# Three of four LayerNorm groups made in the block before, their z kept in the local layer's input buffer, and the first local weights loaded in the second KAN block

## What was changed

`NextNorm` makes the statistics and z of groups 0 to 2 for the following block; that block makes only group 3 (`FIRST = 3`). It is used in the first KAN (for the projections) and in the scan (for the second KAN). z is now a view of `inner`, the input buffer of the local layer, with a slot for each of the 4 groups, so it has no reuse wait. In the KANs `weigh` and `residual` move by one lag. The first local weights are loaded in the second KAN (2 pieces of 128 x 512 for each of the 4 groups) and no longer in the scan (1 piece in each of 8 steps). In the projections GpSimd's bias additions move ahead, and the tables and zeros follow them.

```diff
+class NextNorm:
+    GROUPS = NG - 1
+    def stats(self, dve, n, p):
+        if n < self.GROUPS:
+            ln_stats(self.nc, dve, self.ln, self.s, self.x, n, p)
+    def scale(self, pool, n, p):
+        if n < self.GROUPS:
+            ln_scale(self.nc, pool, self.ln, self.s, self.consts, n, p)
+    def apply(self, dve, n, p):
+        if n < self.GROUPS:
+            ln_apply(self.nc, dve, self.ln, self.s, self.x, self.z, n, p, self.z_next)
...
 # token_wise_kan
-        z = sb("kan_z", [P, 2, G, D])
+        following = NextNorm(nc, sb, S, x, z, consts) if inner is None else None
+        load = W.attention(S, 0, NG) if W else NoLoad()
+        FIRST = 0 if arrived else NextNorm.GROUPS
...
                 def normalise(n, p):
-                    wait_reuse(dve, z_turned, n, 2)
-                    ln_apply(nc, dve, ln, stats, x, z, n, p, z_ready)
+                    if n >= FIRST:
+                        ln_apply(nc, dve, ln, stats, x, z, n, p, z_ready, FIRST)
...
-                pipeline(NG, 2, [(0, statistics), (0, prepare), (1, normalise), (2, out_bias), (3, weigh), (4, residual)] +
-                         ([(5, enter_stats)] if enter else []))(dve)
+                pipeline(NG, 2, [(0, statistics), (0, prepare), (1, normalise), (2, out_bias), (4, weigh)] +
+                         ([(5, residual), (6, enter_stats)] if enter else
+                          [(6, following_z), (5, residual), (5, following_stats)]))(dve)
...
+                pipeline(NG, 2, [(2, turned), (3, relus(0, HID)), (3, lambda n, p: load.high(act, n)), (2, cut_bias)] +
+                         ([(7, enter_inner)] if enter else []))(act)
...
 # decay_memory: GpSimd, then VectorE
-                    pipeline(NG, 2, [(0, lambda n, p: ln_scale(nc, pool, ln, stats, consts, n, p)), (0, zeros), (1, tables),
-                                     (2, add_biases)])(pool)
+                    scale(FIRST, FIRST % 2)
+                    pipeline(NG, 2, [(1, tables), (1, zeros), (0, add_biases)])(pool)
...
-                                     (2, cut_z), (1, normalise), (1, cut_proj), (1, decays), (0, lambda n, p: ln_stats(nc, dve, ln, stats, x, n, p))])(dve)
+                    statistics(FIRST, FIRST % 2)
+                    cut_proj(0, 0)
+                    cut_z(0, 0)
+                    normalise(FIRST, FIRST % 2)
+                    decays(0, 0)
+                    pipeline(NG, 2, [(2, ranks(0)), (1, turn_qk(0)), (2, ranks(1)), (1, turn_qk(1)),
+                                     (2, ranks(2)), (1, turn_qk(2)), (2, ranks(3)), (1, turn_qk(3)),
+                                     (0, lambda n, p: cut_z(n, p) if after_first(n) else None)])(dve)
...
 # memory_scan: GpSimd, ScalarE, VectorE
-        load = W.attention(S, 0, TILES // 2)
-                         lambda n: load.low_on_pool(pool, n - 4))(pool)
+                                    (6, once_in_group(following_scale))])(pool)
-                         lambda n: load.high(act, n - 3))(act)
                 pipeline(TILES, 2, [(0, part_q), (0, set_factor), (4, once_in_two(add_out)), (1, take_own), (1, make_states),
-                                    (4, once_in_two(out_stats)), (5, once_in_two(centre)), (5, once_in_two(add_ln))])(dve)
+                                    (4, once_in_two(out_stats)), (5, once_in_two(centre)), (7, once_in_group(following_z)),
+                                    (5, once_in_two(add_ln)), (6, once_in_group(following_stats))])(dve)
```

More of the change, by code:

```diff
@@ L127, in __init__, with ln_stats @@
             S(f"{name}_{x}") for x in ("parts", "mean_var", "var_eps", "rstd"))
-def ln_stats(nc, dve, b, s, x, n, p):
+def ln_stats(nc, dve, b, s, x, n, p, first=0):
     for j in range(b.g):
@@ L134, in ln_stats @@
         nc.vector.bn_stats(b.parts[:, p, j, :], x[:, at:at + D]).then_inc(s.parts, 1)
-    dve.wait_ge(s.parts, n * b.g + b.g)
+    dve.wait_ge(s.parts, (n - first) * b.g + b.g)
     for j in range(b.g):
@@ L146, in ln_scale, with ln_apply, __init__ @@
     nc.gpsimd.tensor_tensor(b.rstd[:, p, 0:g], b.var_eps[:, p, 0:g], consts[:, 0, 0:g], ALU.pow).then_inc(s.rstd, 1)
-def ln_apply(nc, dve, b, s, x, z, n, p, z_ready, slot=None):
-    dve.wait_ge(s.rstd, n + 1)
+def ln_apply(nc, dve, b, s, x, z, n, p, z_ready, first=0):
+    dve.wait_ge(s.rstd, n - first + 1)
     for j in range(b.g):
         at = (n * b.g + j) * D
-        nc.vector.tensor_scalar(z[:, p if slot is None else slot, j, :], x[:, at:at + D], b.mean_var[:, p, j, 0:1],
+        nc.vector.tensor_scalar(z[:, n, j, :], x[:, at:at + D], b.mean_var[:, p, j, 0:1],
                                 b.rstd[:, p, j:j + 1], ALU.subtract, ALU.mult).then_inc(z_ready, 1)
+class NextNorm:
+    GROUPS = NG - 1
+    def __init__(self, nc, sb, S, x, z, consts):
+        self.nc, self.x, self.z, self.consts = nc, x, z, consts
+        self.ln, self.s, self.z_next = LnBuffers(sb, "next"), LnSems(S, "next_ln"), S("z_next")
+    def stats(self, dve, n, p):
[7 more added lines that the diff above has]
+            ln_apply(self.nc, dve, self.ln, self.s, self.x, self.z, n, p, self.z_next)
 class KanWeights:
@@ L224, in _ @@
                     prefetch(sp)
+                for n in range(NG):
+                    load.issue(sp, n)
             @block.gpsimd
@@ L234, in _, with scale @@
                     nc.gpsimd.memset(kan.b2_rows[:, :], 1.0).then_inc(cleared, 1)
-                pipeline(NG, 2, [(0, lambda n, p: ln_scale(nc, pool, ln, stats, consts, n, p))] +
-                         ([(6, lambda n, p: enter.scale(pool, n, p))] if enter else []))(pool)
+                def scale(n, p):
+                    if n >= FIRST:
+                        ln_scale(nc, pool, ln, stats, consts, n - FIRST, p)
+                pipeline(NG, 2, [(0, scale), (4, lambda n, p: load.low_on_pool(pool, n))] + ([(6, lambda n, p: enter.scale(pool, n, p))] if enter else
+                                                [(6, lambda n, p: following.scale(pool, n, p))]))(pool)
             @block.vector
@@ L293, in statistics @@
                         dve.wait_ge(arrived[n], 16)
-                    ln_stats(nc, dve, ln, stats, x, n, p)
+                    if n >= FIRST:
+                        ln_stats(nc, dve, ln, stats, x, n, p, FIRST)
                 def enter_stats(n, p):
@@ L299, in enter_stats, with following_stats, following_z @@
                     enter.stats(dve, n, p)
-                pipeline(NG, 2, [(0, statistics), (0, prepare), (1, normalise), (2, out_bias), (3, weigh), (4, residual)] +
-                         ([(5, enter_stats)] if enter else []))(dve)
+                def following_stats(n, p):
+                    dve.wait_ge(x_done, n * 2 + 2)
+                    following.stats(dve, n, p)
+                def following_z(n, p):
+                    dve.wait_ge(z_turned, n + 1)
+                    following.apply(dve, n, p)
+                pipeline(NG, 2, [(0, statistics), (0, prepare), (1, normalise), (2, out_bias), (4, weigh)] +
+                         ([(5, residual), (6, enter_stats)] if enter else
+                          [(6, following_z), (5, residual), (5, following_stats)]))(dve)
             @block.scalar
@@ L337, in cut_bias, with enter_inner @@
                     nc.scalar.activation(kan.bias_high[32:33, :], kan.bias_row[32:33, :], ACT.Identity).then_inc(bias_high, 1)
-                pipeline(NG, 2, [(2, turned), (3, relus(0, HID)), (2, cut_bias)] +
-                         ([(7, lambda n, p: enter.apply(act, n, p))] if enter else []))(act)
+                def enter_inner(n, p):
+                    act.wait_ge(z_turned, n + 1)
+                    enter.apply(act, n, p)
+                pipeline(NG, 2, [(2, turned), (3, relus(0, HID)), (3, lambda n, p: load.high(act, n)), (2, cut_bias)] +
+                         ([(7, enter_inner)] if enter else []))(act)
             @block.tensor
@@ L349, in turn @@
                     wait_reuse(pe, zT_ready, n, 1, KD)
[L350 to L355, removed]
+                    if n >= FIRST:
+                        pe.wait_ge(z_ready, (n - FIRST) * G + G)
+                    turn_group(nc, ps_t, z, ident, n).then_inc(z_turned, 1)
                 def sum_bias(n, p):
@@ L436, with decay_memory @@
 DECAY_MIN = 1e-8
-def decay_memory(nc, x, ident, consts, w, loaded, W):
+def decay_memory(nc, x, z, ident, consts, w, loaded):
     DH = 16
@@ L452, in decay_memory @@
         decay = sb("decay", [P, 2 * B])
-        z = sb("z", [P, NG, G, D])
         powers = sb("powers", [P, 2, CL + 8])
@@ L474, in decay_memory @@
             ps_t, ps_q, ps_r, ps_v, = ps("pt", KD), ps("pq", 2), ps("pr", 2), ps("pv", 2)
+            FIRST = NextNorm.GROUPS
             S = Sems(nc)
@@ L502, in add_biases @@
                         row = lambda i: w.rows[:, i, :].unsqueeze(1).to_broadcast([P, G, D])
-                        pool.wait_ge(z_ready, n * G + G)
+                        if n >= FIRST:
+                            pool.wait_ge(z_ready, (n - FIRST) * G + G)
```

(48 more changed lines are left out.)

16 lines of the change are left out of this document (7 added, 9 removed).

## The computation

```python
x = x + 0.5 * kan(ln(x))               # token_wise_kan, first call
x = x + memory_attention(ln(x))        # decay_memory, then memory_scan
x = x + 0.5 * kan(ln(x))               # token_wise_kan, second call
x = x + 0.5 * local_transformer(ln(x)) # two layers, causal windows of 128 tokens
x = x + full_attention(ln(x))
x = x + 0.5 * local_transformer(ln(x))

def kan(z):                            # 64 features, 8 hidden values each
    s = z @ Win + bin_
    h = relu(s[..., None] * W1 + b1)
    return (sum(h * W2, -1) + b2) @ Wout + bout

def memory_attention(z):               # 16 heads, rank 16
    q, k, v, g = projections(z)        # q and k rotated, then to ranks; g a sigmoid
    # M = M * decay + (g k / 4) v^T ;  y = q M ; token after token
    return layernorm(z + y @ out_w.T + out_b) * ln_g + ln_b
```

## The kernel as it stood

| what | value |
|---|---|
| time of three executions | 1802.57, 1810.1, 1916.78 us |
| median | 1810.1 us |
| profiled execution, its own time | 1803.13 us |
| its span, core 2 | 1801.4 us |
| granted TensorE clock, core 2 | 0.909 of full speed |
| busy: PE, DVE, ACT, POOL | 1501.9, 1248.0, 1018.0, 485.7 us |
| first KAN, first to last instruction | to 71.2 us |
| memory's projections begin | 72.5 us |
| memory's scan ends | 282.8 us |
| second KAN begins | 284.3 us |
| local layer begins | 350.7 us |

### One profiled run, no edit

One profiled execution on the slowest core, in us unless ns is written; L12 is line 12 of the kernel. 1 busy time (PEld: TensorE's weight loads), 2 busy tenths in 40 slices (PEclk: granted clock), 3 DMA queues, 4 the chain that ended last, 5 costly groups with the idle time before them and its releaser, 6 DMA issues. The chain is left out here.

```text
span 1801.4 us, 34622 instructions; the slowest of 8 cores (1790.7 to 1801.4 us)
## 1 busy us (share of the span) xinstructions
PE 1501.9 (83%) x12526; PEld 1118.9 (62%) x12526; DVE 1248.0 (69%) x3067; ACT 1018.0 (57%) x2494; POOL 485.7 (27%) x648
## 2 busy tenths in 40 slices
PE   4699995689998798899987886799999967876867
PEld 2366773367887797677877884444444445675657
DVE  3775885589997564799875655388888726853854
ACT  3312543468887443688884442167777734752662
POOL 1272871254542000554520002100000015302310
PEclk9798997799999899899998997779999977987888
DMA  4000100111000100210001104322222111012000
GB/s 107 24 24 18 33 4 1 39 34 36 15 10 6 39 13 6 66 32 19 10 6 33 30 19 120 110 67 60 67 62 62 38 35 48 5 51 61 20 8 15
DMA packets 42857, 65.37 MB, mean 36 GB/s; under 512 B 8426, under 2 KB 26496, under 8 KB 41024
## 3 DMA queue, kind: packets, MB, share of 16 engines
q1 hardware_dynamic: 41472, 62.04, 12.1%
q0 software_dynamic: 288, 0.79, 0.1%
q10 hardware_dynamic: 928, 0.34, 0.1%
HBM read 51.78 MB, written 8.52 MB: 33 GB/s over the span
## 5 line engine op out<-in xcount | busy, mean ns | idle before, releaser
L2274 DVE TENSOR_REDUCE ah_mpart<-ah_ps_m 128x1 f32<-128x1024 f32 x192 | 228.2, 1217 | 54.0 <-PE ah_ps_m L2314 53.9
L2235 ACT ACTIVATE ah_pm<-ah_ps_s 128x512 f32<-128x512 f32 x384 | 204.6, 597 | 59.3 <-PE ah_ps_s L2332 54.7
L1360 POOL TENSOR_TENSOR wa_turned<-wa_by_cos,wa_by_sin 128x1024 f32<-128x1024 f32 x43 | 102.2, 2378 | 286.2 <-DVE wa_by_sin L1475 286.2
L2314 PE MATMUL ah_ps_m<-ah_k_st,ah_q_st 48*128 48x512 f32 x384 | 154.1, 481 | 26.4 <-DVE ah_mpart L2274 15.0
L1411 ACT ACTIVATE wa_pr<-wa_pr,wa_nmx 128x256 f32<-128x256 f32 x336 | 167.0, 509 | 7.4 <-DVE wa_nmx L1523 5.9
L2332 PEld LDWEIGHTS ah_ps_s<-ah_q_st,ah_k_st 50*128 50x128 f32 x512 | 82.2, 190 | 94.7 <-ACT ah_pm L2235 76.4
L2332 PE MATMUL ah_ps_s<-ah_q_st,ah_k_st 50*128 50x512 f32 (+1 forms) x512 | 136.8, 378 | 3.3 <-DMA ah_q_st<-ah_m2T 1.2
L1429 ACT ACTIVATE wa_pT<-wa_ps_p 128x512 f32<-128x512 f32 x168 | 92.5, 597 | 63.1 <-PE wa_ps_p L1631 63.1
L1352 POOL TENSOR_TENSOR wa_rn<-wa_ssm,consts 128x16 f32<-128x16 f32 x43 | 126.8, 2949 | 3.6
L1631 PE MATMUL wa_ps_p<-identity,wa_pr 128*128 128x128 f32 x672 | 105.8, 295 | 22.5 <-ACT wa_pr L1420 17.5
L1517 DVE CUSTOM_DVE_ANT_0 wa_pr<-wa_ps_s,wa_mask 128x256 f32<-128x256 f32 x336 | 121.8, 419 | 3.4 <-PE wa_ps_s L1682 3.0
(11 more groups left out here) (297 smaller groups left out, 4511.0 us busy)
## 6 DMA issues: line engine op xcount, KB each, us to landing
lw_stage<-in_l_w_dram SPq DMA_DIRECT2D x36, 256.0 KB, 3.7
ah_k_st<-k_parts SPq DMA_DIRECT2D x32, 256.0 KB
lw_stage<-in_l_wqkv_dram SPq DMA_DIRECT2D x24, 256.0 KB, 3.0
wa_table_in<-in_l_table_all_dram SPq DMA_DIRECT2D x32, 128.0 KB
k_parts<-ai_parts SPq DMA_DIRECT2D x16, 256.0 KB
ah_k_st<-k_parts SPq DMA_DIRECT2D x32, 128.0 KB
ah_q_st<-q_parts SPq DMA_DIRECT2D x32, 96.0 KB
late<-inner SPq DMA_DIRECT2D x42, 63.5 KB
```

The lines of the kernel that those rows point to most:

```text
L1360: nc.gpsimd.tensor_tensor(turned[:, :, :], by_cos[:, :, :], by_sin[:, :, :], ALU.add).then_inc(sum_done, 1)
L2235: nc.scalar.activation(pm[:, i % RING * COLS:(i % RING + 1) * COLS], ps_s[i % 3][:, :], ACT.Exp, scale=DF ** -0.5).then_inc(p_ready, 1)
L2274: nc.vector.reduce_max(mpart[:, u, i // 2, i % 2:i % 2 + 1], ps_m[i % 2][:, :, :].rearrange("p a k -> p (a k)"), AX_X).then_inc(max_done, 1)
L2314: mm = nc.tensor.matmul(ps_m[i // 2 % 2][:, i % 2, :], q_st[MAX_ROWS, u, t * P:(t + 1) * P].bitcast(F32R), k_st[MAX_ROWS, u, ch * COLS:(ch ...
```

## Forecast, written ahead of the run

The prediction took two block starts to be latency chains (statistics, GpSimd's power, z, transposes). Its terms, -9 - 5 - 4.5 - 3.5 + 2 + 3 + 3 = -14 with perhaps 2 more, gave 1791 us, range 1778 to 1805.

## Measured

Change in run time: -0.79%.

Over 12 executions each, the changed kernel took 1789.26 us (median; before 1803.13). Ratio 0.9921, 95% interval 0.9900 to 0.9941: 0.8% faster, a difference well clear of the noise. Executions in which the cores of one die ran at a lower granted clock are left out of the ratios (not of the medians), and the experiment without the norms made ahead for the projections, of whose four executions two were such, has no ratio and is read by its profiled execution alone.

What follows compares the result with a forecast made beforehand.

Steps and rivals of the forecast that it cites:

- The block starts: Projections and second KAN: z already there lets TensorE transpose at once; 8 us plus about 1 off, and 4.9 us off.
- The 6 us: Projections' start: VectorE still does statistics of group 3, the cut of projection weights and the cut of z, about 6 us.
- The wait for z of group 3: Both KANs: TensorE's 5.7 us wait behind weigh of group 0 goes; about 4.5 us off in the second, 3.5 in the first.
- perhaps 2 more: Beyond the sum of -14: perhaps 2 us more gained in the shorter chains at the low clock.
- With a slot for each group: Second KAN: a slot per group and weigh one lag later remove the z wait, about 4.5 us off on the path.
- The tail of the first KAN: First KAN's end: z of group 1 comes ahead of the last residuals, so the tail grows by 1.5 to 2 us.
- The scan: Scan: VectorE gains some 9.5 us of work for three groups, GpSimd loses eight cuts; counted as +3 us.
- part hides in the ramps: Scan: of the some 9.5 us that three groups bring VectorE, part was to hide in the ramps.
- GpSimd's relief: Scan: GpSimd, busy 19.9 of 20 us, loses eight cuts of 1.28 us; counted within the +3 us.
- The weights in the second KAN: Second KAN: cuts and eight ScalarE copies cost about 3 us, by ScalarE's queue and GpSimd and VectorE hindering each other.

## Afterwards

### Why the prediction was right in its time and wrong in its shares

The forecast was 1791 us (range 1778 to 1805), by a sum of -14 and 2 more, with the two block starts as the largest gains. The time came out at 1789.3, 0.8% less than before. The main cause, though, is one place in VectorE's program. Moving `weigh` (VectorE's sum over the hidden values of the KAN) and `residual` (x plus the KAN's output) one lag later puts z of group 3 ahead of the first weigh in both KANs. In the kernel before VectorE stood idle ahead of that weigh, and only after it wrote the z for which TensorE waited (second KAN, core 0):

```profile
301.83 0.75 DVE L279 SCALAR_TENSOR_TENSOR ff_kan_g<-ff_kan_h,kan_cols,ff_kan_pg 128x512 f32<-128x512 f32 x1 [7.47 <-PE ff_kan_pg L383]
302.68 3.32 DVE L279 SCALAR_TENSOR_TENSOR ff_kan_g<-ff_kan_h,kan_cols,ff_kan_g 128x512 f32<-128x512 f32 x4
305.91 1.38 DVE L154 TENSOR_SCALAR ff_kan_z<-x_tiles,ff_k_ln_mv,ff_k_ln_rstd 128x256 f32<-128x256 f32 x4
...
307.44 1.94 PE L353 MATMUL ff_kan_pt<-identity,ff_kan_z 128*128 128x128 f32 x8 [5.72 <-DVE ff_kan_z L154]
309.17 3.62 PE L371 MATMUL ff_kan_ps<-ff_kan_zT,kan_win 128*128 128x512 f32 x4
```

With this edit alone, z's two slots kept, the KANs took 36.5 and 46.4 us from their first ReLU on, against 43.3 and 53.4 before: 13.8 us. The whole change has 10.7 us on the path from the first ReLU to the local layer. All that it does besides adds up to a small loss: with slots and lag alone the path was 2.4 us shorter still.

- **The block starts, forecast 9 us in the projections (first rotations included) and 4.9 in the second KAN.** Right. The projections' first product came 5.3 us after the block opened instead of 13.8, the rest of that stage was 0.6 shorter, and the second KAN's first transpose came 1.7 us after the scan's last write instead of 6.3. The 6 us that the forecast left in the projections' start were not read off the rows it named, which show no cut of weights or of z; 5.3 were measured.

- **The wait for z of group 3, forecast 4.5 us in the second KAN and 3.5 in the first.** The wait was rightly found, and it is the term that was mis-sized: with slots and lag alone it gave 6.9 and 6.3 us. The price was taken from the wait itself (5.7 us), cut down for what would stand in its place, and that part came out: in the second KAN the 5.72 us became 1.36, in which TensorE waits for ScalarE, 4.4 us less. But behind the wait TensorE was slow as well. In the kernel before on core 0, right after those 5.7 us in which TensorE did nothing, the granted clock from 307.4 to 313 us is 0.50, the lower of the two levels:

```profile
307.40:313.00 5.60, 5.56 (x13) 3.45 (x14) 0.00 (x0) 2.07 (x4) 0.00 (x0) 0.50 0.00 0
```

  The eight transposes and the four products that follow take 1.94 and 3.62 us there, and 1.09 and 1.88 us with z in time. These 2.6 us and the 4.4 of the wait make the 6.9. The prediction had kept only "perhaps 2 more" for the low clock in all places together. "With a slot for each group" was also wrong as a part of the reason: the lag does it without the slots. The Trainium skill, page "Perfetto Trace Analysis", section "Tensor Engine Instruction (MATMUL, LD_WEIGHTS)", says that ScalarE, VectorE and GpSimd are strict FIFO; the traces agree, since z of group 3 needed nothing that wasn't there and still came only after a weigh ahead of which VectorE had waited 7.47 us for TensorE.

- **The tail of the first KAN, forecast 1.5 to 2 us longer.** It cost 4.8: 41.8 us with the norms made ahead, 37.0 without. Only z of group 1 ahead of a residual was counted. The program also puts statistics of group 1 (1.8 us) ahead of the last weigh and z of group 0 (1.3) ahead of an earlier residual, and it has z of group 2 ahead of the last one. On core 0 of the changed kernel:

```profile
51.41 1.41 DVE L134 BATCH_NORM_STATS2 ff_next_ln_parts<-x_tiles 128x6 f32<-128x256 f32 x4
...
53.15 0.71 DVE L311 SCALAR_TENSOR_TENSOR ff_kan_g<-ff_kan_h,kan_cols,ff_kan_pg 128x512 f32<-128x512 f32 x1
...
57.22 1.38 DVE L154 TENSOR_SCALAR inner<-x_tiles,ff_next_ln_mv,ff_next_ln_rstd 128x256 f32<-128x256 f32 x4
58.51 1.28 DVE L319 SCALAR_TENSOR_TENSOR x_tiles<-ff_kan_po,x_tiles 128x512 f32<-128x512 f32 x2
...
59.34 0.76 PE L443 MATMUL ff_kan_po<-kan_out_bias,kan_ones 64*128 64x512 f32 x1 [5.39 <-DVE x_tiles L319]
60.03 2.07 PE L445 MATMUL ff_kan_po<-kan_wout,ff_kan_g 128*128 128x256 f32 x4
```

  The reader sees the chain: statistics, then weigh, z, residual, and only then TensorE, which has stood 5.39 us. The same place with slots and lag only, without the norms made ahead, on the same core:

```profile
58.14 0.76 PE L442 MATMUL ff_kan_po<-kan_out_bias,kan_ones 64*128 64x512 f32 x1 [2.10 <-DVE x_tiles L319]
58.84 2.07 PE L444 MATMUL ff_kan_po<-kan_wout,ff_kan_g 128*128 128x256 f32 x4
```

  The wait is 2.10 us, and an earlier one of 0.82 us isn't there: together 4.1 of the 4.5 us by which this core's stage is longer. The clock is no part of this price: the four products take 2.07 us in both.

- **The scan, forecast 3 us longer.** It took 7.5 more. That "part hides in the ramps" failed: three groups at 3.2 us of VectorE are 9.5 us, and without them the scan took 115.6 us against 123.9, so 8.3 us were paid. And GpSimd's relief, which was to pay for some of it, was worth nothing that shows: from tile 2's copy of y to the last tile's, most cores took 90.1 to 90.3 us with its eight cuts and 90.4 to 90.6 without them, both times without the norms. GpSimd was busy 19.9 of 20 us in the middle of the scan and still did not set its pace: the step was 6.28 us on most tiles with its cuts and without.

- **The weights in the second KAN, forecast 3 us.** They cost 3.9 (50.3 us against 46.4 with the weights back in the scan). The trace shows how, on core 0: ScalarE's two copies of a group take 1.2 to 1.3 us, and TensorE's wait for ScalarE's eviction grows from 1.36 to 2.05 us. VectorE's weigh is slowed while GpSimd cuts, and TensorE's waits for the residual behind it grow by 1.0 and 1.8 us (none and 3.93 us become 1.02 and 5.75). First the changed kernel, then the kernel with slots and lag only (tile `ff_kan_g`, core 0; ns min/median/max):

```profile
L311 DVE SCALAR_TENSOR_TENSOR ff_kan_g<-ff_kan_h,kan_cols,ff_kan_g x16: 750/894/1717, 293.1 to 319.9; 128x512 f32<-128x512 f32 x16
L311 DVE SCALAR_TENSOR_TENSOR ff_kan_g<-ff_kan_h,kan_cols,ff_kan_pg x4: 715/747/748, 292.2 to 315.5; 128x512 f32<-128x512 f32 x4
```

```profile
L311 DVE SCALAR_TENSOR_TENSOR ff_kan_g<-ff_kan_h,kan_cols,ff_kan_g x16: 750/752/754, 296.5 to 320.5; 128x512 f32<-128x512 f32 x16
L311 DVE SCALAR_TENSOR_TENSOR ff_kan_g<-ff_kan_h,kan_cols,ff_kan_pg x4: 717/746/748, 295.6 to 317.1; 128x512 f32<-128x512 f32 x4
```

  The median of 894 hides two kinds of steps. Of the sixteen that read h and g from SBUF, eight keep their 750 to 752 ns, and the eight that meet a cut take 1035 to 1717. Each of these eight ends 0.54 to 0.55 us after the cut does, as here, where the cut ends at 319.21 and the step at 319.76:

```profile
317.95 1.26 POOL L1261 TENSOR_TENSOR lw_wo_low<-lw_stage,lw_wo_high 128x512 fp32r<-128x512 f32 x1
318.04 1.72 DVE L311 SCALAR_TENSOR_TENSOR ff_kan_g<-ff_kan_h,kan_cols,ff_kan_g 128x512 f32<-128x512 f32 x1
```

  Alone a step takes 0.75 us, so it does at most 0.2 us of it beside the cut and is otherwise held until the cut is done. The first step of a group, whose g comes from PSUM, keeps its 747 ns, though little of it lies beside a cut. The Trainium skill, page "GPSIMD Engine Reference", section "1. Specifications", names contention of GpSimd with VectorE instructions that have two SBUF inputs; the 1717 ns agree.

- **The sum.** It came near by luck. Its errors cancel: 5 us too little gain for the lag, against 3 too little loss for the first KAN's tail, 4.5 for the scan and 1 for the weights. The sum of 14 us, with 2 more, stands against 10.7 measured on the path. And the 16 us were taken from about 1807, between the two times then known, while the median of twelve executions is 1803.1. The medians differ by 13.9 us; in the profiled executions 11.2 us lie ahead of the local layer. Another 3 us (1445.2 us of rest before, 1442.2 after, 1438.7 to 1441.3 in the profiled executions of the six other kernels) lie in code that the change doesn't touch; their cause stays open.

### What to carry to other kernels

Before work is moved to another block, look at the order inside each engine's program: here one z behind one weigh was worth 13.8 us of 1803 in the two KANs, and a lag number removed it. Work made ahead for the next block is paid in the block before, at nearly the full price where its engine is on the path (9.5 us of VectorE's time in the scan, 8.3 us paid for 4.6 gained, a loss) and at less where that engine has idle time (the same work in the first KAN, 4.8 paid for 9.1 gained); so price each boundary by itself, and keep only those that pay: with lag, slots and the first boundary alone the kernel took 1780.6 us. A busy share of 99% on an engine doesn't say that it sets the pace: taking the cuts from GpSimd gave the scan nothing that shows. And look where the new work makes an in-order engine stand: GpSimd stood 6.8 us in front of the following norm's power and was then late with the scan's own.

### What the runs showed of the hardware that was not expected

- Shortening an idle time of TensorE from 5.7 to 1.4 us gained 6.9 us and not 4.4. Behind the long one the granted clock was 0.50, and the next eight transposes and four 128x512 products took 1.94 and 3.62 us; behind the short one they took 1.09 and 1.88.
- A VectorE instruction with both inputs in SBUF (scalar_tensor_tensor, 128x512, 752 ns alone) that met a GpSimd cut of 128x512 ended 0.54 to 0.55 us after the cut, in all of eight cases on core 0, and took up to 1717 ns.
- A power of 128x4 values on GpSimd takes 1.0 to 1.1 us in the KANs and the scan (mean 1085 ns in the scan). VectorE waited 0.86 us for a small power queued there behind another norm's, and 2.16 us with one cut of 128x512 (1.28 us) queued ahead of it as well. The norms cost the scan 8.3 us without the cuts and 12.1 with them (128.5 against 116.4).
